# A wavelet, attention and ternary feed-forward tower: image 0's tokens by 0/1 products, and the slots of the attention stage laid out anew with a lead of eight

## The chip, the cores and the metric

The kernel runs on the 8 cores of one Trainium2 chip. Each core has its own four of the 32 images and nothing is exchanged between cores, so all eight run the same program on different data. The metric is the device time of the slowest core in microseconds (us), median of several runs.

## What is computed

For each image (256 x 256, float32):

```
img -> 3 levels of Haar analysis -> details (h, v, d) of each level, and a low band
gates: sigmoid(low . Wa + ba); per level softmax over 3 of (details . Wd + bd)
h  = 3 levels of Haar synthesis of the gated bands            # 256 tokens x 256
xn = (h - mean) / sqrt(var + 1e-5)                            # layer norm 1
k = v = xn @ Wk ; q = xn @ Wq                                 # 16 heads of 16
h  = h + softmax(q k^T * 256^-0.5) v @ Wo + bo
z  = layernorm(layernorm(h)) * gamma + beta
w_q = clip(round(Wf / (mean|Wf| + 1e-5)), -1, 1)
h  = h + clip(z * 128 / max|z|, +-(128 - 1e-5)) @ w_q * (max|z| * mean|Wf| / 128)
```

The maximum max|z| is taken in the kernel over the four images of a core, and everything but a small correction term is float32.

## The kernel before

Names: PE is TensorE, DVE VectorE, ACT ScalarE, POOL GpSimd, SP the engine that only issues DMAs. T = E = 256, H = 16 heads, QC = EC = 2 halves of 128, NI = 4 images. The order of instructions on each engine is written out by hand; engines meet only at semaphores (`x_ok` counts).

**The ramp.** Two images are one group (`img0`, `img1`), laid over the partitions in strips of rows. DVE does the analysis of group 0, the gate products, the softmaxes and the synthesis (`back_rows`, `back_columns`), which leaves `img[0]` with tokens still in strips. Four DMAs (`token_block_in`, two issued by SP and two by ACT) lay them out as `h1` (128 tokens on the partitions) for images 0 and 1. DVE takes mean and variance (`variance1`), POOL the inverse root (`rstd`), DVE `normalised1`; PE transposes `xn`, `project` makes keys and queries. While DVE does the synthesis, PE has nothing to do and multiplies a matrix by the identity (`wake`, counts in `WARM`). The synthesis of group 1 (images 2 and 3) is POOL's, after ACT has scaled each level's bands by the gates (`gate_scale(1, l)`), in slot 0; then four more DMAs on SP (`tokens_in(1)`) and `variance1(2)`, `variance1(3)` on DVE.

**Scores.** The softmax subtracts a maximum per query. So each head's scores are made twice. A *piece* is the first time: PE writes a 256 x 256 block to a bank of PSUM, and DVE takes its row maxima (`negm`). `maxima_rows` transposes the maxima on PE, ACT copies them (`mT`), and SP sends them by DMA into spare rows of `qx` (`max_rows`), so that the second product (`score`) already has the maximum subtracted. ACT takes its exponential to `prob`.

**Slots.** A slot is one image's attention. It has 16 steps h. At each even h PE issues a *burst*: the scores of heads h and h+1 of this image, and two pieces that lie LEAD heads further on, interleaved, four products of 32 rows each side by side. The pieces use two banks of PSUM and the scores two, so a burst waits for DVE's maxima and ACT's exponentials of the burst before. LEAD is 12: the ramp makes 12 pieces, the slots 26 bursts (8, 8, 8 and 2), and the last 12 heads of image 3 come as three bursts of four scores each, without pieces. After a burst come the slot's other products, placed by tables in `Slot` and by h: `values(i, quad)` (probabilities times values, 16 matmul records), `keys_by_token`, `tokens` and `transposes` (4 transposes each), `project` of a later image (two calls for keys, two for queries), `by_token` (output projection), `maxima_rows`. DVE does one piece per h and, behind some of them, one thing more, also at even h, which is between the two pieces of a burst; ACT does the same with its exponentials.

```
    def piece_bank(g):
        return [ps_m[0], ps_m[1], ps_c, ps_s[0]][g % 4] if g < LEAD else ps_m[g % 2]
    def piece_free(g):            # PE, ahead of a piece
        ...
        elif g >= LEAD:
            pe.wait_ge(max_ok, g - 1)
```

**The tail.** After the last burst of four: the last quads of values, image 3's output projection, its norms, the feed-forward products of all images, the core's maximum, a correction, and four output DMAs.

## Time and profile before

| | |
|---|---|
| median of 3 runs | 173.91 us (173.77 to 174.03) |
| the profiled execution's own time | 174.27 us |
| its span on the slowest core (core 6) | 172.2 us (cores: 169.7 to 172.2) |
| granted TensorE clock, mean of the cores | 0.94 to 0.96 |
| PE busy | 123.3 us, 72% of the span |
| DVE busy | 102.8 us, 60% |
| ACT busy | 71.6 us, 42% |
| POOL busy | 27.5 us, 16% |

All rows are of core 6. A row of the timeline is: start, duration, engine, line of the kernel, operation, written<-read, shapes, count of merged instructions, and in brackets the idle time of that engine before it with what ended it. One float32 matmul is two records. The profiled execution's time lies 2.1 us above its span and 0.36 us above the median.

### The profile page before, as it was taken

To read this page: it belongs to the slowest core of one execution; us is meant where nothing else is said; L and a number is where in the kernel's file an instruction comes from. 1 tells how busy PE (TensorE), PEld (TensorE's weight loads), DVE (VectorE), ACT (ScalarE), POOL (GpSimd) and SP (SyncE) were. 2 spreads that over 40 slices of the span, in tenths; PEclk is the share of its full clock that TensorE was granted. 3 is DMA by queue.
4 is the path that set the end of the run, shared out by engine and by line. 5 is a ranking of instruction groups with operands and counts; after the bars stand their busy time and mean duration, and the time that the engine had idled before them with its cause. 6 is when DMAs were issued, how large, how long until landed. Compare 5 with 4: busy or idle time off the path is not lost.

```text
span 172.2 us, 3016 instructions; the slowest of 8 cores (169.7 to 172.2 us)
## 1 busy us (share of the span) xinstructions
PE 123.3 (72%) x1088; PEld 83.5 (49%) x1088; DVE 102.8 (60%) x284; ACT 71.6 (42%) x154; POOL 27.5 (16%) x44
## 2 busy tenths in 40 slices
PE   0001997799946786589969669678789687999890
PEld 0001785566634444246546445345545445577770
DVE  1687997788863424741727625566756453248891
ACT  2000400533747435341865263746364574633250
POOL 5000004000025950250200000001050025001100
PEclk9999999999975569956999999999999999999999
DMA  4997031000000050000000000000000000000015
GB/s 142 221 283 294 3 78 44 0 0 4 2 0 0 6 121 3 2 0 4 2 0 5 0 0 5 1 0 6 0 0 6 0 2 6 0 0 4 0 48 198
DMA packets 4046, 6.40 MB, mean 37 GB/s; under 512 B 512, under 2 KB 2624, under 8 KB 3904
## 3 DMA queue, kind: packets, MB, share of 16 engines
q1 hardware_dynamic: 3488, 5.95, 12.0%
q10 hardware_dynamic: 544, 0.26, 0.7%
q8 instruction: 9, 0.15, 0.4%
q14 instruction: 5, 0.04, 0.1%
HBM read 4.05 MB, written 1.05 MB: 30 GB/s over the span
## 4 chain that ended last, share of the span: by engine, by line
PE 48%; DVE 24%; DMA 9%; ACT 8%; issue 6%; SPq 1%; POOL 1%; DVEq 0%; ACTq 0%
PE ps_s L937 20%; DVE negm L725 13%; DMA gw<-gate_w 6%; PE ps_o L979 5%; PE ps_a L878 5%; DVE prob L573 3%; PE ps_a L870 2%; DMA h<-img 2%; PE ps_m L916 2%; PE ps_m L1092 2%; ACT prob L505 2%; PE ps_b L885 2%; ACT qx L405 2%; ACT kx L430 1%; PE ps_a L893 1%
## 5 line engine op out<-in xcount | busy, mean ns | idle before, releaser
L725 DVE TENSOR_REDUCE negm<-ps_m 128x2 f32<-128x512 f32 x58 | 38.0, 687 | 43.1 <-PE ps_m L916 41.4
L505 ACT ACTIVATE prob<-ps_s 128x512 f32<-128x512 f32 x58 | 32.6, 597 | 45.7 <-PE ps_s L937 40.7
L937 PE MATMUL ps_s<-qx,kx 32*128 32x256 f32 x232 | 36.2, 430 | 21.1 <-DVE negm L725 14.5
L937 PEld LDWEIGHTS ps_s<-qx,kx 32*128 32x128 f32 x232 | 23.5, 203 | 30.8 <-ACT prob L505 16.4
L916 PE MATMUL ps_m<-kp,qx 32*128 32x256 f32 x232 | 36.2, 433 | 1.1 <-ACT qx L405 0.8
L916 PEld LDWEIGHTS ps_m<-kp,qx 32*128 32x128 f32 x232 | 21.9, 203 | 1.9 <-issue 1.9
L979 PE MATMUL ps_o<-prob,vaug 128*32 128x256 f32 x256 | 18.4, 408 | 0.0
L1001 PE MATMUL ps_s<-w_attn,ident 128*128 128x256 f32 x40 | 11.6, 452 | 2.5 <-DVE gate L603 2.3
L878 PE MATMUL ps_a<-xnT,w_attn 128*128 128x256 f32 x32 | 9.9, 457 | 2.7 <-ACT attT L405 1.4
L997 PE MATMUL ps_o<-gpart,blk 128*128 128x10 f32 x4 | 0.9, 289 | 14.6 <-DVE gpart L573 14.6
L1001 PEld LDWEIGHTS ps_s<-w_attn,ident 128*128 128x128 f32 x40 | 9.0, 232 | 4.5 <-issue 2.4
L979 PEld LDWEIGHTS ps_o<-prob,vaug 128*32 128x32 f32 x256 | 6.9, 113 | 8.2 <-issue 5.6
L363 POOL TENSOR_SCALAR rs<-mv 128x2 f32<-128x2 f32 x4 | 0.8, 193 | 55.2 <-DVE mv L757 55.2
L878 PEld LDWEIGHTS ps_a<-xnT,w_attn 128*128 128x128 f32 x32 | 6.8, 225 | 5.4 <-issue 1.8
L573 DVE CUSTOM_DVE_ANT_0 prob<-coef,gw 128x48 f32<-128x48 f32 (+3 forms) x20 | 8.4, 470 | 0.5 <-DMA gw<-gate_w 0.4
L878 PE MATMUL ps_b<-xnT,w_attn 128*128 128x256 f32 x32 | 8.0, 389 | 0.0
L997 PEld LDWEIGHTS ps_o<-gpart,blk 128*128 128x128 f32 x4 | 0.9, 250 | 14.7 <-issue 14.6
L405 ACT ACTIVATE qx<-ps_b,parity 128x512 f32<-128x512 f32 (+1 forms) x10 | 5.5, 600 | 5.6 <-PE ps_b L878 5.6
L405 ACT ACTIVATE oT<-ps_o 128x256 f32<-128x256 f32 x16 | 6.3, 391 | 3.1 <-PE ps_o L979 3.1
L405 ACT ACTIVATE xnT<-ps_a 128x512 f32<-128x512 f32 x3 | 1.8, 604 | 12.7 <-PE ps_a L870 12.7
L430 ACT ACTIVATE kx<-ps_a,parity 128x512 f32<-128x512 f32 (+1 forms) x10 | 6.4, 692 | 0.9 <-DVE kp L628 0.8
L878 PEld LDWEIGHTS ps_b<-xnT,w_attn 128*128 128x128 f32 x32 | 5.8, 190 | 1.7 <-issue 1.0
(156 smaller groups left out, 203.1 us busy)
## 6 DMA issues: line engine op xcount, KB each, us to landing
gw<-gate_w SPq DMA_DIRECT2D x1, 1152.0 KB, 10.1
img<-x SPq DMA_DIRECT2D x2, 512.0 KB, 8.3
out<-prob SPq DMA_DIRECT2D x4, 256.0 KB, 2.1
h<-img SPq DMA_DIRECT2D x6, 128.0 KB, 2.8
w_attn<-attn_w SPq DMA_DIRECT2D x1, 512.0 KB, 12.4
w_ffn<-ffn_w SPq DMA_DIRECT2D x1, 512.0 KB, 12.4
w_rows<-rows SPq DMA_DIRECT2D x1, 384.0 KB, 13.6
gw<-gate_w SPq DMA_DIRECT2D x1, 368.0 KB, 6.6
```

Source lines behind the costliest of these rows:

```text
L405: return act.activation(to, from_, ACT.Copy, scale=scale)
L430: last = act.activation(kx[:, i, here, odd], ps[:, 0:size * T].rearrange("p (f t) -> p f t", f=size), ACT.Identity, bias=parity[:, 1 - odd ...
L505: act.activation(flat(prob[:, h % 8]), score_bank(H * i + h)[:], ACT.Exp, scale=SCALE).then_inc(exp_ok, 1)
L573: done = dve.tensor_tensor_reduce(out=junk[:, start:start + size], in0=data, in1=gw[:, start:start + size], scale=1.0, scalar=0.0, op0=ALU ...
L725: dve.tensor_reduce(negm[:, i % 2, half, :, n % HC], scores, AX.X, ALU.max, negate=True).then_inc(max_ok, 1)
L870: last = pe.transpose(ps[:, e * T + c * P:e * T + (c + 1) * P], tile[:, c, e * P:(e + 1) * P], ident[:])
L878: last = pe.matmul(ps[:, here], w_attn[:, 1 - side, e, f * P:(f + 1) * P], xnT[:, i % 2, e], start=(e == 0), stop=(e == EC - 1))
L885: last = pe.matmul(ps[:, c * E:(c + 1) * E], tileT[:, e, c * P:(c + 1) * P], w[:, e], start=(e == 0), stop=(e == EC - 1))
L916: done = pe.matmul(piece_bank(g)[:, c * T:(c + 1) * T], qx[rows, i, half, odd, c * P:(c + 1) * P], kp[rows, i, half], start=True, stop=True)
L937: done = pe.matmul(score_bank(n)[:, c * T:(c + 1) * T], kx[rows, i, half, odd, c * P:(c + 1) * P], qx[rows, i, half, odd], start=True, sto ...
L979: last = pe.matmul(ps_o[j * 2 * D:(j + 1) * 2 * D, 0:T], vaug[:, i, c, HC * (quad // 2) + 2 * j + quad % 2], prob[:, (4 * quad + j) % 8, c ...
L1001: pe.matmul(ps[:, 0:E], ident[:], w_attn[:, 0, 0], start=True, stop=True)
```

## The change

1. **Image 0's tokens by products.** A 0/1 matrix `spread` is built on DVE at the start. `tokens_by_rows` on PE multiplies it with the strips of `img[0]` (8 products with 32 rows contracted), and image 0's tokens stand in two banks of PSUM. DVE takes variance and normalisation straight from there, ACT copies them to `h1` later. Image 1's still go by DMA. The last synthesis step of DVE is cut in two (`rec_part`), and the counts of `wake` are now 9 and 7 ahead of these products and 5 behind them, with no wait between the 9 and the 7 and none between the 7 and the products.
2. **The ramp's order.** Image 1's analysis is threaded through image 0's norm on DVE, both large gate products go ahead of the first maxima, `LEAD` is 8, image 1's projections leave the ramp.
3. **Slots.** Maxima go by quads of heads (4 rows, one DMA each) instead of halves; projections by half for every image; all side work of DVE and ACT stands at odd h; the projections of image i+1 all stand in slot i; the gates of images 2 and 3 (`gate_scale(1, l)`) are at h = 5, 7, 9 of slot 0 instead of 1, 2, 3; `variance1(2)` and `(3)` at h = 11 and 13 instead of 12 and 14; SP sends the tokens of images 2 and 3 around the maxima of image 1. Slot 0 has extra `wake`s (`WARM_SLOT`). 28 bursts with pieces (8, 8, 8, 4) and two of four scores.

```
-LEAD = 12
+LEAD = 8
+FOURS = H * (NI - 1) + 8
-WARM = (9, 8, 2)
+WARM = (9, 7, 5)
+WARM_SLOT = {0: 1, 8: 1, 10: 2, 12: 1}
```

PE: the products with `spread`, and the ramp's first part.

```
+            def tokens_by_rows():
+
+                rows_per = IP // CB
+                for r in range(RB // QC):
+                    if r % 2 == 0:
+                        pe.wait_ge(rec_part, r // 2 + 1)
+                    for b in range(CB):
+                        rows = slice(b * rows_per, (b + 1) * rows_per)
+                        last = pe.matmul((ps_c, ps_s[1])[b][:, 0:T], spread[rows, r], img[0][rows, r * T:(r + 1) * T],
+                                         start=(r == 0), stop=(r == RB // QC - 1))
+                last.then_inc(tok_ps, 1)
+
             def ramp():
                 gate_sums(0)
                 pe.wait_ge(attn_w_in, 16)
                 pe.wait_ge(gate_ok, 1)
                 wake(WARM[0])
-                pe.wait_ge(rec_ok, 1)
                 wake(WARM[1])
-                pe.wait_ge(var1_ok, 1)
+                tokens_by_rows()
                 wake(WARM[2])
                 pe.wait_ge(xn_ok, 1)
                 transposes(ps_a, xn[:, 0]).then_inc(xnT_ps, 1)
```

DVE: the variance from PSUM, and image 1's analysis around it.

```
+            def variance1_first():
+                dve.wait_ge(tok_ps, 1)
+                for b in range(CB):
+                    for c in range(QC):
+                        last = dve.bn_stats(bn0[:, c, b], tokens_0[b][:, c])
+                link(last)
+                for c in range(QC):
...
                 dve.wait_ge(x_in[1], 16)
-                link(forward(dve, seq, 1, 0))
+                cur, half, even, odd, bands = haar_views(1, 0)
+                dve.tensor_tensor(half[:, 0], cur[:, :, 0], cur[:, :, 1], ALU.add)
+                variance1_first()
+                link(dve.tensor_tensor(half[:, 1], cur[:, :, 0], cur[:, :, 1], ALU.subtract))
+                dve.tensor_tensor(bands[:, 0::2], even, odd, ALU.add)
+                normalised1_first()
+                link(dve.tensor_tensor(bands[:, 1::2], even, odd, ALU.subtract))
                 link(forward(dve, seq, 1, 1))
-                variance1(0)
                 variance1(1)
-                normalised1(0)
+                link(forward(dve, seq, 1, 2))
                 normalised1(1)
-                link(forward(dve, seq, 1, 2))
                 dve.wait_ge(gprod, 1)
                 for n in (9, 6, 7, 8, 3, 4, 5):
                     gate_product(1, n)
                 plain(0, 0, ps_a)
                 gate_product(1, 0)
+                gate_product(1, 1)
```

PE: the maxima of a quad.

```
-            def maxima_rows(i, half, ps):
-                pe.wait_ge(max_ok, H * i + HC * (half + 1))
-                for c in range(QC):
-                    last = pe.transpose(ps[0:HC, c * P:(c + 1) * P], negm[:, i % 2, half, c], ident[:])
+            def maxima_rows(i, q, ps):
+                pe.wait_ge(max_ok, H * i + 4 * (q + 1))
+                for c in range(QC):
+                    last = pe.transpose(ps[0:4, c * P:(c + 1) * P], negm[:, i % 2, q // 2, c, 4 * (q % 2):4 * (q % 2) + 4],
```

ACT in a slot, behind the exponential of h.

```
+                    if h == 3:
+                        if t.s == 0:
+                            gate_exp(1)
+                        max_row(i, 2, ps_c)
                     if h == 5:
-                        max_row(t.img(0), 1, ps_c)
-                    if h == 3 and t.has(-1):
-                        evac_oT(t.img(-1), 3)
+                        evac_oT(i, 0)
+                        if t.has(1):
+                            queries(i + 1, 0, ps_c)
+                        if t.s == 0:
+                            gate_scale(1, 2)
+                    if h == 7:
+                        max_row(i, 3, ps_c)
+                        if t.s == 0:
+                            gate_scale(1, 1)
+                        if t.has(1):
+                            keys(i + 1, 0)
+                    if h == 7 and not t.has(1):
+                        evac_attT(i - 1)
+                    if h == 9:
+                        if t.has(1):
+                            evac_oT(i, 1)
+                        if t.s == 0:
+                            gate_scale(1, 0)
+                        if t.has(1) and t.has(-1):
+                            evac_attT(i - 1)
```

PE in a slot, behind the burst of h (removed lines left out).

```
+                    if h == 0:
+                        if t.has(-1):
+                            values(i - 1, 3)
+                        else:
+                            gate_sums(1)
+                        pe.wait_ge(kp_ok, halves_done(i, 1))
+                        if t.has(-2):
+                            pe.wait_ge(h2_ok, i - 1)
+                        keys_by_token(i)
+                        if t.has(-1) and t.has(1):
+                            pe.wait_ge(mT_ok, quads_done(i, 1))
+                            pe.wait_ge(xn_ok, i + 2)
+                            transposes(ps_c, xn[:, (i + 1) % 2]).then_inc(xnT_ps, 1)
+                    if h == 2:
+                        if t.has(1):
+                            pe.wait_ge(xnT_ok, i + 2)
+                            pe.wait_ge(qx_ok, halves_done(i, 1))
+                            project(i + 1, 0, 0, ps_b)
+                        if t.has(-1):
+                            pe.wait_ge(v_ok, i + 1)
+                            tokens(i - 1, 0, ps_a)
+                        pe.wait_ge(mT_ok, quads_done(i, 1))
+                        maxima_rows(i, 2, ps_c)
                     if h == 4:
+                        values(i, 0)
+                        if t.has(1):
+                            pe.wait_ge(mT_ok, quads_done(i, 2))
+                            project(i + 1, 0, 1, ps_c)
+                        else:
+                            pe.wait_ge(qx_ok, halves_done(i, 1))
+                            tokens(i - 1, 1, ps_b)
+                    if h == 6:
+                        if t.has(1):
+                            if t.has(-1):
+                                pe.wait_ge(att_ok, 2 * (i - 1) + 1)
+                                tokens(i - 1, 1, ps_a)
+                            pe.wait_ge(kp_ok, halves_done(i + 1, 0))
+                            project(i + 1, 1, 0, ps_b)
+                            pe.wait_ge(qx_ok, halves_done(i + 1, 0))
+                        else:
+                            pe.wait_ge(mT_ok, quads_done(i, 2))
+                        maxima_rows(i, 3, ps_c)
+                        if not t.has(1):
+                            heads_by_column(i - 1)
+                    if h == 8 and t.has(1):
+                        values(i, 1)
                         if t.has(-1):
+                            heads_by_column(i - 1)
+                        else:
+                            pe.wait_ge(mean_sum, 1)
+                            pe.wait_ge(mT_ok, quads_done(i, 3))
+                            pe.matmul(ps_c[:, 0:1], ones[:], fs[:, 0:1], start=True, stop=True).then_inc(mean_ps, 1)
+                    if h == 10 and t.has(1):
+                        if t.has(-1):
+                            pe.wait_ge(attT_ok, i)
+                            by_token(ps_a, attT, wo, 0)
+                        if t.has(-2):
+                            pe.wait_ge(kp_ok, halves_done(i + 1, 1))
+                            pe.wait_ge(zb_ok, i - 1)
+                            transposes(ps_b, z[:, (i - 2) % 2]).then_inc(zT_ps, 1)
+                        pe.wait_ge(beta_ok, 1)
+                        pe.wait_ge(mT_ok, quads_done(i, 3))
+                        maxima_rows(i + 1, 0, ps_c)
                     if h == 12 and t.has(1):
+                        values(i, 2)
+                        if t.has(-1):
+                            by_token(ps_a, attT, wo, 1).then_inc(proj_ps, 1)
+                    if h == 14 and t.has(1):
+                        pe.wait_ge(kp_ok, halves_done(i + 1, 1))
+                        if t.has(-2):
+                            pe.wait_ge(zT_ok, i - 1)
+                        project(i + 1, 1, 1, ps_b)
+                        pe.wait_ge(mT_ok, quads_done(i + 1, 0))
+                        maxima_rows(i + 1, 1, ps_c)
+                    if h in WARM_SLOT and t.s == 0:
+                        pe.wait_ge(v_ok, 1)
+                        wake(WARM_SLOT[h], ps_a)
+                    if h == 8 and not t.has(1):
+                        pe.wait_ge(attT_ok, i)
+                        pe.wait_ge(att_ok, 2 * i)
+                        for c in range(QC):
+                            last = by_token(ps_b, attT, wo, c)
+                        last.then_inc(proj_ps, 1)
+                        values(i, 1)
+                        pe.wait_ge(zb_ok, i - 1)
+                        transposes(ps_a, z[:, (i - 2) % 2]).then_inc(zT_ps, 1)
+                    if h == 12 and not t.has(1):
+                        pe.wait_ge(zT_ok, i - 1)
+                        tokens(i, 0, ps_a)
+                        values(i, 2)
+                        for c in range(QC):
+                            feed_forward(0, c)
```

What PE does in the ramp once image 0's gates are known. Before: `L997` is the sum of the gate products, `L1001` are the wakes, `L870` the transposes of image 0's `xn`.

```order
L997 MATMUL ps_o<-gpart,blk 128x10
L1001 MATMUL ps_s<-w_attn,ident 128x256 x19
L870 MATMUL ps_a<-ident,xn 128x128 x4
L1001 MATMUL ps_s<-w_attn,ident 128x256
L878 MATMUL ps_a<-xnT,w_attn 128x256 x2
```

And now (`L1087` wakes, `L1097` the products with `spread`, `L959` the transposes of `xn`):

```order
L1083 MATMUL ps_o<-gpart,blk 128x10
L1087 MATMUL ps_s<-w_attn,ident 128x256 x16
L1097 MATMUL ps_c<-img,spread 128x256
L1097 MATMUL ps_s<-img,spread 128x256
...
L1087 MATMUL ps_s<-w_attn,ident 128x256 x5
L959 MATMUL ps_a<-ident,xn 128x128 x4
```

The eight products stand behind 16 wakes, where before 17 wakes stood ahead of the wait for image 0's variance.

DVE in the ramp, from the end of image 0's synthesis: before, with the analysis of group 1 (`L262` to `L265`) ahead of the variance (`L702`, `L705`) and `xn` (`L713`):

```order
L276 TENSOR_TENSOR img<-sd 128x512
L262 TENSOR_TENSOR sd<-img 128x512
L263 TENSOR_TENSOR sd<-img 128x512
L264 TENSOR_TENSOR coef<-sd 128x2x256
L265 TENSOR_TENSOR coef<-sd 128x2x256
...
L702 BN_STATS bn<-h 128x6 x2
L705 BN_AGGR mv<-bn 128x2 x2
```

And now, with the variance of image 0 (`L754`) second behind the synthesis (`L694`, `L695`):

```order
L694 TENSOR_TENSOR img<-sd 128x256
L695 TENSOR_TENSOR img<-sd 128x256
L701 TENSOR_TENSOR sd<-img 128x512
L754 BN_STATS bn<-ps_c 128x6 x2
L754 BN_STATS bn<-ps_s 128x6 x2
L757 BN_AGGR mv<-bn 128x2 x2
L703 TENSOR_TENSOR sd<-img 128x512
L704 TENSOR_TENSOR coef<-sd 128x2x256
L764 TENSOR_SCALAR xn<-ps_c,mv,rstd 128x128 x2
```

The rest of group 1's analysis, which stood ahead of image 0's variance, now stands behind it.

DVE in slot 0: before, from the mean of the feed-forward weights (`L684`, h = 4) on; `L725` are maxima of pieces, `L702` and `L705` the variances of images 2 and 3:

```order
L684 TENSOR_SCALAR fs<-ps_o 128x1
L725 TENSOR_REDUCE negm<-ps_m 128x2 x8
L702 BN_STATS bn<-h 128x6 x2
L705 BN_AGGR mv<-bn 128x2 x2
L725 TENSOR_REDUCE negm<-ps_m 128x2
L713 TENSOR_SCALAR xn<-h,mv,rstd 128x256 x2
```

And now, from the same instruction (`L731`, h = 9; maxima `L794`, variances `L771`, `L774`):

```order
L731 TENSOR_SCALAR fs<-ps_c 128x1
L794 TENSOR_REDUCE negm<-ps_m 128x2 x2
L771 BN_STATS bn<-h 128x6 x2
L774 BN_AGGR mv<-bn 128x2 x2
L794 TENSOR_REDUCE negm<-ps_m 128x2 x2
L771 BN_STATS bn<-h 128x6 x2
```

The variance of image 2 came behind 13 pieces of slot 0 and comes behind 12; what it needs was scaled by ACT at h = 1 to 3 and now is at h = 5 to 9, as ACT's rows in slot 0 show. Before (`L505` exponentials, `L405` with `coef` the scaling, 16, 64 and 256 elements for levels 2, 1, 0):

```order
L505 ACTIVATE prob<-ps_s 128x512
L405 ACTIVATE coef<-coef,gate 128x16 x4
L505 ACTIVATE prob<-ps_s 128x512
L405 ACTIVATE coef<-coef,gate 128x64 x3
L505 ACTIVATE prob<-ps_s 128x512
L405 ACTIVATE coef<-coef,gate 128x256 x3
```

And now (`L518` exponentials, `L423` scaling and other copies, `L443` keys):

```order
L423 ACTIVATE qx<-ps_c,parity 128x256 x2
L423 ACTIVATE coef<-coef,gate 128x16 x4
L518 ACTIVATE prob<-ps_s 128x512 x2
L423 ACTIVATE mT<-ps_c 4x256
L423 ACTIVATE coef<-coef,gate 128x64 x3
L443 ACTIVATE kx<-kp,parity 128x256 x2
L518 ACTIVATE prob<-ps_s 128x512 x2
L423 ACTIVATE oT<-ps_o 128x256
L423 ACTIVATE coef<-coef,gate 128x256 x3
```

A whole burst with its side work now lies between one level's scaling and the next.

## Rows read from the trace of the kernel before

**Rows 1.** The page: span, and PE's busy time.

```profile
span 172.2 us, 3016 instructions; the slowest of 8 cores (169.7 to 172.2 us)
PE 123.3 (72%) x1088; PEld 83.5 (49%) x1088; DVE 102.8 (60%) x284; ACT 71.6 (42%) x154; POOL 27.5 (16%) x44
```

**Rows 2.** Waits of DVE: who waited for whom, us, times, longest.

```profile
DVE negm L725 <- PE ps_m L916: 41.4, 25, 6.0
```

**Rows 3.** Stretches: ramp, slots 0 to 3, tail: busy us by engine, clock.

```profile
0.00:46.10 46.10, 26.19 (x142) 20.02 (x143) 35.91 (x128) 10.92 (x23) 4.34 (x12) 1.00 0.35 100
46.10:79.85 33.75, 23.78 (x198) 14.14 (x198) 14.83 (x39) 15.19 (x38) 13.20 (x19) 0.70 0.08 17
79.85:109.97 30.12, 24.29 (x249) 15.99 (x249) 16.42 (x34) 17.00 (x34) 1.28 (x1) 0.99 0.01 2
109.97:133.27 23.30, 18.30 (x225) 11.54 (x225) 14.16 (x31) 11.63 (x25) 3.44 (x4) 1.00 0.01 2
133.27:147.94 14.67, 11.41 (x136) 7.08 (x135) 6.67 (x18) 8.66 (x18) 3.44 (x4) 1.00 0.01 2
147.94:172.20 24.26, 19.32 (x143) 14.74 (x142) 14.79 (x37) 8.22 (x17) 1.78 (x4) 1.00 0.12 44
```

**Rows 4.** Timeline of slot 2: two bursts and the maxima between, side products.

```profile
112.63 0.48 PE L937 MATMUL ps_s<-qx,kx 32*128 32x256 f32 x2 [1.51 <-DVE negm L725]
113.85 1.29 DVE L725 TENSOR_REDUCE negm<-ps_m 128x2 f32<-128x512 f32 x2 [1.37 <-PE ps_m L916]
115.28 0.48 PE L937 MATMUL ps_s<-qx,kx 32*128 32x256 f32 x2 [0.51 <-DVE negm L725]
...
119.01 1.07 PE L979 MATMUL ps_o<-prob,vaug 128*32 128x256 f32 x16
120.01 0.66 PE L987 MATMUL ps_b<-ident,oT 128*128 128x128 f32 x4
```

**Rows 5.** Timeline of PE: projections in slot 1, full and half clock.

```profile
81.07 1.99 PE L878 MATMUL ps_b<-xnT,w_attn 128*128 128x256 f32 x8
76.14 3.78 PE L878 MATMUL ps_a<-xnT,w_attn 128*128 128x256 f32 x8 [0.69 <-ACT xnT L405]
```

**Rows 6.** PE in the ramp: the wakes; two stretches of them.

```profile
17.53 9.87 PE L1001 MATMUL ps_s<-w_attn,ident 128*128 128x256 f32 x34 [2.31 <-DVE gate L603]
17.50:22.50 5.00, 4.97 (x13) 1.00 0.00 0
22.50:27.50 5.00, 4.89 (x23) 1.00 0.48 105
```

**Rows 7.** DVE in the ramp: synthesis ends, image 0's `xn`, its keys.

```profile
21.86 0.69 DVE L276 TENSOR_TENSOR img<-sd 128x512 f32<-128x512 f32 x1
28.66 0.73 DVE L713 TENSOR_SCALAR xn<-h,mv,rstd 128x256 f32<-128x256 f32 x2 [0.22 <-POOL rstd L353]
32.31 0.42 DVE L628 COPY kp<-ps_a 128x256 f32<-128x256 f32 x1
```

**Rows 8.** Images 2 and 3 in slot 0: ACT, POOL, SP, and DMA landing.

```profile
53.48 1.29 ACT L405 ACTIVATE coef<-coef,gate 128x256 f32<-128x256 f32 x3
55.15 1.26 POOL L269 TENSOR_TENSOR sd<-coef 128x512 f32<-128x512 f32 x1
60.24 2.70 SPq L304 DMA_DIRECT2D h<-img  x4
DMA to landing us min/median/max: 2.7/2.9/3.8
```

**Rows 9.** Bursts of PE behind its longer idle times.

```profile
49.72 0.80 PE L937 MATMUL ps_s<-qx,kx 32*128 32x256 f32 x2 [2.47 <-DVE negm L725]
71.81 0.48 PE L937 MATMUL ps_s<-qx,kx 32*128 32x256 f32 x2 [2.12 <-DVE negm L725]
98.00 0.48 PE L937 MATMUL ps_s<-qx,kx 32*128 32x256 f32 x2 [1.65 <-DVE negm L725]
```

**Rows 10.** The second burst of four scores.

```profile
143.30 0.48 PE L937 MATMUL ps_s<-qx,kx 32*128 32x256 f32 x2 [1.30 <-DMA qx<-mT]
```

429 lines of the change are left out of this document (190 added, 239 removed).

## The prediction

> **What bounds the kernel now.** I read the page first: PE is busy 72% of a 172.2 us span [rows 1], so it is not full, and no other engine is. The waits of DVE come next: its maxima waited 41.4 us for pieces, in 25 waits [rows 2]. The timeline of slot 2 shows why. A burst starts at 112.63, DVE starts its two maxima 1.22 later, needs 1.28 for both, and the next burst follows at 115.28 [rows 4]. A period is 2.65 us and neither engine can shorten it alone. Beside it PE has 2.65 - 1.07 = 1.6 us free and DVE 1.4. What exceeds that lengthens the period.
>
> The stretches [rows 3] show where more than the period is spent. 26 bursts would take 69 us. The three slots and two bursts took about 92: slot 2 23.30 us for 8 bursts (21.2 at least), slot 1 30.12, slot 0 33.75, with a mean granted clock of 0.70. So slots 0 and 1 are the slack. The ramp takes 46.1 us with DVE busy 35.9, and is bound by DVE.
>
> **The ramp.** Image 0's `xn` began at 28.66, after a synthesis that ended at 22.55 [rows 7]. By DMA the tokens took the time between. The products need only the synthesis, but stand behind 16 wakes on PE, and a wake doesn't end early. Before, 34 records of wakes ran from 17.53 for 9.87 us without a gap: 13 in the first 5 us, 23 in the next 5 [rows 6]. That is 0.38 us a record and then 0.22, though the granted clock reads 1.00 in both. So 32 records end at 17.53 + 9.3 = **26.8**, not when the synthesis ends. The fast records are the last ones, so the end moves little with the count.
>
> The products themselves have no row. The nearest are a burst's: 8 products of 32 rows, four side by side, in 1.07 us [rows 4]. Here two stand side by side, so 4 x 0.43 = 1.7 us is my value (each product two records at 0.21, from half of 1.99 us for 8 projection records, less latency [rows 5]). One after the other would be 3.4, all hidden 1.0. By the Trainium skill, page TensorEngine Tiling (Array Packing), section Tiling Modes, different tiles run in parallel but a change of mode drains the array; the first half gives the 1.7 and the second would add a pause I don't price. Tokens are then ready at 28.6.
>
> DVE reaches `variance1_first` 0.75 us after 22.6, at 23.3, and waits 5.3 us there with all the rest of group 1's analysis behind it. From 28.6: four statistics of 128 columns, 1.0 us (between 0.8 and the 1.5 of four of 256); aggregates 0.3; POOL's root 1.1, in which DVE does two analysis steps of 0.61 each; four normalisations 1.0. `xn` is done at 32.3, against 29.4 before. Then on DVE: rest of the analysis 0.6 + 1.0 + 0.6, image 1's variance 1.0, a wait for POOL 0.5, `xn` 0.75, seven gate products 1.3: keys of image 0 are copied at **38.2** instead of 32.31 [rows 7]. ACT's copy of the tokens (0.8) is hidden behind PE's transposes but for 0.2, and that behind DVE. Building `spread` lies ahead of x's arrival; uncovered it would be under 2.4 us (six times the 0.4 of a small copy).
>
> From 38.2: copy 0.35, two large gate products 1.75, four maxima 2.4, a copy 0.35, maxima to rows and four pieces 1.4, four maxima 2.5, `maxima_rows` and two wakes 1.2. The first burst starts at **48.0** instead of 46.1 [rows 3], although four pieces fewer are made. So +1.9.
>
> **Slot 0.** LEAD 8 makes a new wait. `maxima_rows` at h = 2, 6, 10, 14 needs the pieces of the burst just issued, so PE waits there until 2.5 us after the burst's start, transposes 0.3, and the period is 2.85. Behind that wait stands the next burst, which waits for the same maxima anyway: the price is 0.2 to 0.3, four times a slot. DVE's and ACT's side work at odd h lies beside PE's burst up to about 1.4 us and costs nothing there.
>
> By PE's sums, and ACT's where the gate scaling pushes the exponentials back, the bursts of slot 0 follow each other after 3.5, 2.85, 3.15, 2.95, 3.3, 3.75 us. The burst of h = 12 is issued 19.5 us in. But DVE, at h = 11, waits for image 2's tokens. ACT ends scaling level 0 behind the exponentials of h = 9, 4.85 us after burst 8 (1.25 for the scaling [rows 8]). POOL's last level took from 55.15 to 60.21, 5.05 us. SP then issues two DMAs of 0.67 each, and the last lands 2.9 after its issue [rows 8]: 3.6. Together the tokens stand 13.5 us after burst 8, and DVE wants them 5.8 us after it. **DVE waits 7.7 us**, PE about 6, then variance 1.05 and two maxima 1.3: the burst of h = 14 comes 16.0 us after burst 8, not 10. Image 3's tokens are in time. Without ACT's delays the wait is still 6.8. [...]
>
> PE's idle time costs clock too. Behind idle times of 2.47 and 2.12 us [rows 9] the kernel before ran at half clock: projections of 8 records took 3.78 us instead of 1.99 [rows 5]. Behind 1.65 it didn't. So burst 14 runs at half clock, 4.3 instead of 2.85, and 0.5 more falls on slot 1. Slot 0 is 12.45 + 16.0 + 4.3 = **32.7** (before 33.75).
>
> **Slots 1 to 3.** PE's sums by kind: burst 1.07, values 1.0, a projection or output call 0.92, four transposes 0.63 [rows 4, 5]. h = 0 has burst, values and two sets of transposes, 3.3; h = 4 and 12 burst, values, projection, 3.0; h = 2, 6, 10, 14 2.85 to 2.9; h = 8 2.75: 23.6 us. With the 0.5, slot 1 is 24.1 and slot 2 23.6. The same sums give 22.9 for slot 2 of before against 23.30 measured, so I add 0.4 to each slot, 1.6 in all. Before, 30.12 and 23.30 [rows 3]: **-6.0 and +0.3**. The gain in slot 1 is its real source: the projections of two images and the ternary weights no longer meet in one slot, and the clock holds. Slot 3 has four bursts, 2.75 + 2.85 + 2.75 + 3.5 = 11.8, then 4.55 from one burst of four to the other (scores 1.07, output projection 1.85, values 1.0, transposes 0.63). That is 16.35 instead of 14.67, +1.7; the 1.30 us that PE waited for the maxima's DMA [rows 10] is gone, since its row of maxima comes a whole burst earlier. The tail loses one set of transposes (0.45): 23.8 for 24.26.
>
> **Sum.** 48.0 + 32.7 + 24.1 + 23.6 + 16.35 + 23.8 = 168.6, plus 1.6 = 170.2 us of span, 2.0 under 172.2. The profiled execution took 174.27, 0.36 over the median. So 173.91 - 2.0 = **171.9 us**. A measurement of this kernel tells about 0.2%, 0.35 us.
>
> **Rivals.**
> *The clock falls at the start of slot 0* (slower). By my times PE idles 2.3 us before the last maxima of the ramp, between the 2.12 and 2.47 behind which the clock fell, with only 1.1 us of small work before the first burst. At half clock the first three bursts cost 5.2, 4.35 and about 5 instead of 3.5, 2.85 and 3.15: +4.4, giving 176.3. Against it: the wakes in slot 0, and no such fall in the ramp of before, where PE was busier. It decides if that idle time passes about 2.1 us. 0.25.
> *It falls inside the ramp*, where PE idles 1.5, 1.2 and 1.1 us in a row: pieces and projections of image 0 double, partly behind DVE, +2.2, 174.1. 0.10.
> *The slots are longer than the sums* (slower): other waits between ACT, PE and DVE as in slot 1 of before. Two us more a slot in two slots is +4, 175.9. 0.08.
> *The ramp keeps its promise*: were the clock up sooner and the products done when the synthesis is, the first burst would start at 42.6 and the time be 166.5. Against it: the 34 records without gap. 0.07.
> *The tokens of images 2 and 3 are not late*, or DVE's wait is mostly absorbed: 6 us less, 166. It would need POOL's 5 us to start before h = 9. 0.05.
> *My sum*, 169.5 to 173.5 by the bounds (products -0.7 to +1.7, statistics and allowance about 1 each way): 0.45.
>
> **Numbers.** Faster: my sum but for its upper edge (0.42), the two early cases (0.12), a little of the ramp's fall: 0.57. Slower: the clock at slot 0 (0.25), the longer slots (0.08), edges: 0.34. Same 0.09. The range for 8 in 10 leaves out half of each end: 167.0 to 176.6.
>
> **What would show it.** Right: DVE's statistics from `ps_c` wait about 5 us for PE's products, which start near 27; the first burst near 48; DVE's statistics at h = 11 of slot 0 wait 7 to 8 us for the DMA `h<-img`, PE's burst 14 comes 9 us behind burst 12, half clock follows; slots 1 and 2 take 24 us each at full clock, with PE waiting 0.2 to 0.3 us for maxima four times a slot; no wait for `qx<-mT` between the last two bursts of four. Wrong: a clock under 1.0 from 46 us on, a first burst before 45 or after 50, or slots 1 and 2 over 26.

## The result

The changed kernel takes **180.76 us** (median, 180.71 to 180.91) beside 173.84 us (173.56 to 174.03) for the kernel before on the same chip: ratio 1.0401 (1.0385 to 1.0418), 6.9 us slower. The prediction was 171.9 us, in a range of 167.0 to 176.6: it has the wrong sign, and the time lies outside. Ratios, here and below, are of fast executions alone (those in which no die of the chip ran longer at a lower clock), while medians are of all, so that the two can differ a little.

The page of the profile after (core 3, the slowest, from which the rows of after below are too; the others' spans are 174.6 to 177.3 us, the clocks 0.94 to 0.96):

```profile
span 178.7 us, 3181 instructions; the slowest of 8 cores (174.6 to 178.7 us)
PE 133.4 (75%) x1140; PEld 88.2 (49%) x1140; DVE 105.1 (59%) x299; ACT 79.4 (44%) x176; POOL 28.2 (16%) x44
PEclk9999999995899999965589999999999999999999
```

Beside [rows 1], PE is busy 10 us longer. The stretches, cut at bursts as in [rows 3] (start:end, length, busy us of PE, PEld, DVE, ACT and POOL, granted clock, DMA share, GB/s):

```profile
0.00:52.06 52.06, 28.18 (x132) 21.01 (x133) 35.11 (x132) 9.63 (x22) 5.07 (x12) 0.93 0.30 83
52.06:86.12 34.06, 23.50 (x219) 14.00 (x219) 15.60 (x43) 17.65 (x44) 13.21 (x19) 0.86 0.08 17
86.12:113.71 27.59, 25.24 (x244) 15.29 (x245) 16.16 (x36) 16.90 (x36) 1.27 (x1) 0.92 0.01 2
113.71:139.20 25.49, 23.64 (x248) 14.83 (x249) 15.12 (x33) 17.45 (x37) 3.44 (x4) 1.00 0.01 2
139.20:155.94 16.74, 13.91 (x161) 8.75 (x161) 9.76 (x23) 9.55 (x20) 3.43 (x4) 1.00 0.01 2
155.94:178.70 22.76, 18.89 (x139) 14.31 (x138) 13.35 (x34) 8.23 (x17) 1.77 (x4) 1.00 0.13 47
```

| us | before | predicted (0.4 added to each slot) | after | after less predicted |
|---|---|---|---|---|
| ramp | 46.10 | 48.0 | 52.06 | +4.1 |
| slot 0 | 33.75 | 33.1 | 34.06 | +1.0 |
| slot 1 | 30.12 | 24.5 | 27.59 | +3.1 |
| slot 2 | 23.30 | 24.0 | 25.49 | +1.5 |
| slot 3 | 14.67 | 16.75 | 16.74 | 0.0 |
| tail | 24.26 | 23.8 | 22.76 | -1.0 |
| span | 172.2 | 170.2 | 178.7 | +8.5 |

**The ramp.** The timeline, in order of time. It answers to [rows 6] and [rows 7]:

```profile
26.79 0.48 PE L1097 MATMUL ps_c<-img,spread 32*128 32x256 f32 x1
26.79 0.48 PE L1097 MATMUL ps_s<-img,spread 32*128 32x256 f32 x1
...
28.83 0.50 DVE L754 BATCH_NORM_STATS2 bn<-ps_c 128x6 f32<-128x128 f32 x2 [5.72 <-PE ps_s L1097]
...
33.34 0.65 PE L959 MATMUL ps_a<-ident,xn 128*128 128x128 f32 x4 [2.20 <-DVE xn L764]
...
38.01 0.66 PE L959 MATMUL ps_s<-ident,xn 128*128 128x128 f32 x4 [1.33 <-DVE xn L782]
...
39.19 0.42 DVE L670 COPY kp<-ps_a 128x256 f32<-128x256 f32 x1
40.08 0.80 PE L1004 MATMUL ps_m<-kp,qx 32*128 32x256 f32 x2 [1.41 <-DVE kp L670]
...
43.11 1.91 PE L966 MATMUL ps_a<-xnT,w_attn 128*128 128x256 f32 x4
...
50.89 0.38 PE L987 MATMUL ps_s<-ident,negm 128*4 128x128 f32 x2 [2.02 <-DVE negm L794]
```

The products start at 26.79, behind the wakes, and end at 28.8; DVE waits 5.72 us for them (4.8 to 6.3 on the other cores). Up to the copy of the keys (39.19, predicted 38.2) the ramp is 1.0 us late. Then the pieces have records of 0.80 instead of 0.48 us. The granted clock fell from 1.00 to 0.50 between 39 and 40 us, among PE's idle times of 2.20, 1.33 and 1.41 us. The projection of four records takes 1.91 instead of 1.13, and from the keys to the first burst it takes 12.9 us instead of 9.8.

**Slot 0 and what follows it.** The one long wait, from the waits of DVE (who waited for whom, us, times, longest), and the three bursts behind it, from the timeline:

```profile
DVE bn L771 <- DMA h<-img: 7.6, 1, 7.6
```

```profile
80.58 0.80 PE L1023 MATMUL ps_s<-qx,kx 32*128 32x256 f32 x2 [5.82 <-DVE negm L794]
...
86.12 0.80 PE L1023 MATMUL ps_s<-qx,kx 32*128 32x256 f32 x2 [1.02 <-ACT qx L423]
...
91.26 0.48 PE L1023 MATMUL ps_s<-qx,kx 32*128 32x256 f32 x2
```

From 80.58 to 91.26 two periods take 5.54 and 5.14 us, with records of 0.80. The first of them takes 5.2 to 5.5 us on all eight cores, the second 5.1 on cores 3, 5, 6 and 7, and 3.10 on the other four, where full clock was back by then.

**Slot 2** shows a slot with nothing but its own work. Its eight periods are 3.10, 3.24, 3.14, 3.32, 2.66, 3.24, 3.14 and 3.65 us; before, four in a row were 2.66, 2.65, 2.66 and 3.34. The row of maxima between two bursts:

```profile
116.81 0.48 PE L1023 MATMUL ps_s<-qx,kx 32*128 32x256 f32 x2
...
117.89 1.13 PE L966 MATMUL ps_b<-xnT,w_attn 128*128 128x256 f32 x4
118.06 1.29 DVE L794 TENSOR_REDUCE negm<-ps_m 128x2 f32<-128x512 f32 x2 [1.20 <-PE ps_m L1004]
118.85 0.60 PE L1073 MATMUL ps_a<-ident,oT 128*128 128x128 f32 x4
119.50 0.38 PE L987 MATMUL ps_c<-ident,negm 128*4 128x128 f32 x2
120.05 0.48 PE L1023 MATMUL ps_s<-qx,kx 32*128 32x256 f32 x2 [0.17 <-issue]
...
121.12 0.59 PEld L1065 LDWEIGHTS ps_o<-prob,vaug 128*32 128x32 f32 x16 [0.33 <-issue]
...
122.12 0.73 PEld L966 LDWEIGHTS ps_c<-xnT,w_attn 128*128 128x128 f32 x4 [0.41 <-issue]
...
138.23 0.38 PE L987 MATMUL ps_c<-ident,negm 128*4 128x128 f32 x2 [0.48 <-DVE negm L794]
139.20 0.48 PE L1023 MATMUL ps_s<-qx,kx 32*128 32x256 f32 x2 [0.59 <-ACT qx L423]
```

PE is busy 23.64 of the slot's 25.49 us. Up to the burst at 120.05 (and likewise at h = 6 and 10) it waits for nobody: DVE's maxima end at 119.35, PE comes to their transposes at 119.50, and the next burst follows 0.55 us later, of which 0.17 is a pause. In the last period, h = 14, it does wait: 0.48 us for DVE's maxima, and 0.59 for ACT's copy of the next image's queries. By the Trainium skill, page TensorEngine Tiling (Array Packing), section Tiling Modes, TensorE drains when the tiling mode changes. The trace agrees: the weight loads (PEld) pause for 0.33 us between the burst's tiles of 32 rows and those of 32 columns for values, and for 0.41 between those and the projection's whole array.

### The profile page after: what moved, and what is told of

Its sections match the earlier page's. It is cut to its first block, busy times and chain, and to the rows that moved or that the text cites. A ratio compares the mean times of both kernels' runs of the same rounds, so it can differ in the third digit from the quotient of the medians.

```text
span 178.7 us, 3181 instructions; the slowest of 8 cores (174.6 to 178.7 us)
## 1 busy us (share of the span) xinstructions
PE 133.4 (75%) x1140; PEld 88.2 (49%) x1140; DVE 105.1 (59%) x299; ACT 79.4 (44%) x176; POOL 28.2 (16%) x44
## 4 chain that ended last, share of the span: by engine, by line
PE 61%; DVE 13%; DMA 7%; issue 6%; ACT 5%; POOL 4%; SPq 1%; DVEq 0%; POOLq 0%
PE ps_s L1023 17%; PE ps_o L1065 8%; DVE negm L794 6%; DMA gw<-gate_w 5%; PE ps_s L1087 5%; PE ps_b L966 4%; PE ps_m L1004 3%; DVE prob L617 2%; PE ps_c L987 2%; PE ps_m L1245 2%; PE ps_c L966 2%; PE ps_a L972 2%; ACT prob L518 2%; PE ps_a L959 2%; DMA h<-img 2%
## 5 line engine op out<-in xcount | busy, mean ns | idle before, releaser
L794 DVE TENSOR_REDUCE negm<-ps_m 128x2 f32<-128x512 f32 x60 | 38.7, 688 | 39.3 <-PE ps_m L1004 35.8
L518 ACT ACTIVATE prob<-ps_s 128x512 f32<-128x512 f32 x60 | 32.5, 593 | 27.9 <-PE ps_s L1023 27.0
L1023 PEld LDWEIGHTS ps_s<-qx,kx 32*128 32x128 f32 x240 | 22.6, 193 | 18.5 <-issue 17.6
L1087 PE MATMUL ps_s<-w_attn,ident 128*128 128x256 f32 x44 | 12.6, 451 | 2.3 <-DVE gate L647 2.3
L966 PE MATMUL ps_b<-xnT,w_attn 128*128 128x256 f32 x44 | 13.6, 438 | 0.0
L1087 PEld LDWEIGHTS ps_s<-w_attn,ident 128*128 128x128 f32 x44 | 9.9, 232 | 4.4 <-issue 2.7
L987 PE MATMUL ps_c<-ident,negm 128*4 128x128 f32 x28 | 5.6, 281 | 6.8 <-DVE negm L794 6.6
L966 PEld LDWEIGHTS ps_b<-xnT,w_attn 128*128 128x128 f32 x44 | 8.7, 215 | 3.7 <-issue 2.0
L375 POOL TENSOR_TENSOR h<-h,w_rows 128x512 f32<-128x512 f32 x4 | 5.0, 1268 | 26.4 <-DVE xn L782 26.4
L423 ACT ACTIVATE qx<-ps_b,parity 128x256 f32<-128x256 f32 x10 | 4.2, 471 | 10.3 <-PE ps_b L966 10.3
L423 ACT ACTIVATE mT<-ps_c 4x256 f32<-4x256 f32 x14 | 5.2, 371 | 8.1 <-PE ps_c L987 8.0
L443 ACT ACTIVATE kx<-kp,parity 128x256 f32<-128x256 f32 x16 | 8.6, 587 | 0.0
L423 ACT ACTIVATE oT<-ps_o 128x256 f32<-128x256 f32 x16 | 6.2, 384 | 4.0 <-PE ps_o L1065 4.0
```

Source lines behind the costliest of these rows:

```text
L375: pool.tensor_tensor(h1[:, i], h1[:, i], bo_v, ALU.add).then_inc(bo_ok, 1)
L423: return act.activation(to, from_, ACT.Copy, scale=scale)
L443: last = act.activation(kx[:, i, f, odd], kp[:, i, f], ACT.Identity, bias=parity[:, 1 - odd:2 - odd], scale=parity[:, odd:odd + 1])
L518: act.activation(flat(prob[:, h % 8]), score_bank(H * i + h)[:], ACT.Exp, scale=SCALE).then_inc(exp_ok, 1)
L794: dve.tensor_reduce(negm[:, i % 2, half, :, n % HC], scores, AX.X, ALU.max, negate=True).then_inc(max_ok, 1)
L966: last = pe.matmul(ps[:, 0:T], w_attn[:, 1 - side, e, f * P:(f + 1) * P], xnT[:, i % 2, e], start=(e == 0), stop=(e == EC - 1))
```

## The experiments

These are eleven kernels, in three sets and in this order (the expectations count them by it). Ratios are to the kernel before, run beside them. Where a time is given as so much under or over that of another kernel, it is the difference of the two ratios in us, since the sets ran on different chips. Line numbers differ a little between them.

**Fewer wakes** (e1_warm).

```
-WARM = (9, 7, 5)
+WARM = (9, 0, 9)
```

> The 7 wakes of the middle group are left out, so the products of image 0's tokens stand behind 9 wakes instead of 16, and 9 instead of 5 wakes follow them. Theory A (DVE's wait of 5.7 us for ps_s from the products, in the ramp, is on the path): 9 wakes end near 17.2 + 18 x 0.3 = 22.6 to 23.4 us, the products end near 25, the wait shrinks to about 1.5 to 2 us, the first burst starts at 47 to 49 instead of 52.06, and the time falls by 3 to 5 us, to 176 to 178. Theory B (the ramp is bound by what DVE does later, or the clock is lost for want of the wakes): the first burst stays over 51 and the time within 1 us of 180.8.

Measured 177.94 us, ratio 1.0164 (1.0075 to 1.0254), against 1.0401: 4 us less, with an interval of 1.6 us each way. DVE waits 1.6 to 2.9 us, and the first burst starts between 45.7 and 46.9 on seven cores. What was won is more than the wait: in the changed kernel the clock falls in the ramp on all eight cores, here on one (core 7, whose first burst comes at 48.58). The run changed two things: the products are earlier, and the four more wakes behind them fill the idle time of 2.20 us ahead of `xn`, so it doesn't tell the two apart. Theory A holds. But the same program now differs from core to core at the start of slot 0. Core 0 and core 3, timeline of PE:

```profile
44.56 0.38 PE L987 MATMUL ps_s<-ident,negm 128*4 128x128 f32 x2 [1.99 <-DVE negm L794]
45.73 0.48 PE L1023 MATMUL ps_s<-qx,kx 32*128 32x256 f32 x2
...
49.22 0.48 PE L1023 MATMUL ps_s<-qx,kx 32*128 32x256 f32 x2
```

```profile
45.38 0.38 PE L987 MATMUL ps_s<-ident,negm 128*4 128x128 f32 x2 [1.99 <-DVE negm L794]
...
46.86 0.80 PE L1023 MATMUL ps_s<-qx,kx 32*128 32x256 f32 x2
...
52.32 0.80 PE L1023 MATMUL ps_s<-qx,kx 32*128 32x256 f32 x2
```

Behind the same idle time of 1.99 us the clock held on core 0 and fell on core 3. There the first two periods are 5.46 and 4.31 us instead of 3.49 and 3.27. Every execution of this kernel spreads like that: the cores' spans lie between 169.5 and 176.2 us.

**Tokens by transfer again** (e2_dma): part 1 undone, and with it DVE's order and the wakes of the ramp; the new slots kept.

```
-wake(WARM[0]); wake(WARM[1]); tokens_by_rows(); wake(WARM[2])
+wake(9); pe.wait_ge(rec_part, 2); wake(8); pe.wait_ge(var1_ok, 1); wake(2)
-(DVE: first half step, statistics from ps_c/ps_s, rest of the analysis)
+(DVE: two analysis levels, then the statistics of h1, as before)
+tokens_in(0, 0)
```

> The first part of the change is undone: image 0's tokens come by transfer again, wakes and DVE's order in the ramp are those of the kernel before, and the new slots stay as they are. Theory A (the ramp's loss of 6 us is the products' and the clock's behind them): the first burst starts at 46 or 47, with LEAD 8 perhaps at 45, the time falls by 5 to 7 us, to 174 to 176, and the slots take what they took. Theory B (the ramp's loss belongs to LEAD 8, to keys made from kp and to the new order of maxima): the first burst stays near 50 and the time falls by 2 us at most.

Measured 174.50 us, ratio 0.9955 (0.9906 to 1.0004), 7.7 us under the changed kernel. The first burst starts between 42.4 and 44.7, earlier than either theory had it. Theory A holds, and more: without part 1 the new ramp is about 2 us *shorter* than that of before (first bursts at 45.2 to 46.2), since it makes four pieces fewer. The first period is 3.48 on core 1 and 3.95 to 5.32 on the seven others: the clock again.

**Images 2 and 3 never late** (e3_h1).

```
+for b in range(CB): sp.dma_start(h1[:, g * GI + i, ...], x[g, first:...])   # ahead of slot 0
```

> Images 2 and 3 take their tokens straight from the input, early in the ramp, instead of from the gated synthesis (the synthesis is still computed, its result is left out of the tokens), so that DVE's statistics at h = 11 of slot 0 never wait for a transfer. Theory A (the wait of 7.6 us for h<-img, with PE's wait of 5.8 and the half clock behind it, is what slot 0 is long by): burst 14 comes some 5 us behind burst 12 instead of 8.6 and at full clock, slot 0 falls from 34.1 to about 26 and slot 1 by 1.5 to 2.5, so the time falls by 8 to 10 us, to 171 to 173. Theory B (DVE's later work or ACT's gate scaling is late anyway): it falls by less than 4.

This kernel leaves the gated synthesis out of the tokens of images 2 and 3, so it computes something else and only prices the wait. Measured 171.64 us, ratio 0.9861 (0.9830 to 0.9891): 9.4 us under the changed kernel. Slots 0, 1 and 2 of its slowest core:

```profile
52.05:78.45 26.40, 21.43 (x219) 12.76 (x219) 15.25 (x42) 17.80 (x44) 11.23 (x18) 1.00 0.01 2
78.45:104.16 25.71, 23.21 (x244) 14.33 (x245) 16.60 (x38) 16.96 (x36) 3.22 (x3) 1.00 0.01 2
104.16:129.66 25.50, 23.64 (x249) 14.84 (x249) 15.12 (x33) 17.45 (x37) 3.44 (x4) 1.00 0.01 2
```

Slot 0 loses 7.7 us, slot 1 1.9, slot 2 nothing. Theory A holds. With the clock at 1.00 a new slot takes 25.5 us.

**The maxima behind the next burst** (e4_max).

```
-(h = 2, 6, 10, 14)  maxima_rows(...)          # ahead of the next burst
+(h = 4, 8, 12, 0)   burst(i, h); maxima_rows(...)
```

> Each slot's transposes of maxima stand behind the next burst on PE instead of ahead of it. Theory A (the wait for fresh maxima delays the burst behind it by 0.65 us, not by the 0.2 to 0.3 of the prediction): periods of 3.2 to 3.3 fall to 2.7 to 2.9 at h = 2, 6, 10, 14, each slot loses up to 2 us, slot 2 comes to 23.5 to 24.2 instead of 25.5, and the time falls by 4 to 6 us, to 175 to 177. Theory B (those periods are set by the maxima of DVE plus PE's other work in the same slot, so moving the transposes only moves the wait, or ACT's row then comes too late for the scores): slot 2 stays over 25 and the time within 1 us.

Measured 182.96 us, ratio 1.0513 (1.0457 to 1.0569): 2 us **slower** than the changed kernel, as neither theory had it. Slot 2 has the periods 3.41, 2.69, 3.45, 2.68, 3.91, 2.65, 3.45, 3.66. Those of h = 2, 6 and 10 lost 0.55 to 0.64 as said, but h = 14 stayed at 3.66, h = 0, 4 and 12 took 0.31 more, and h = 8 took 1.25 more:

```profile
129.02 0.38 PE L987 MATMUL ps_c<-ident,negm 128*4 128x128 f32 x2
...
129.44 0.37 ACT L423 ACTIVATE mT<-ps_c 4x256 f32<-4x256 f32 x1 [1.93 <-PE ps_c L987]
129.72 1.08 ACT L443 ACTIVATE kx<-kp,parity 128x256 f32<-128x256 f32 x2
130.70 1.05 ACT L518 ACTIVATE prob<-ps_s 128x512 f32<-128x512 f32 x2
...
131.85 0.48 PE L1023 MATMUL ps_s<-qx,kx 32*128 32x256 f32 x2 [0.86 <-ACT prob L518]
```

ACT waits for the row and makes the keys before it comes to the exponentials, and the burst behind waits for those. Between the last two bursts of four it lost 1.3 us more (5.90 instead of 4.59), and burst 14 of slot 0 came 9.8 us behind burst 12 instead of 8.6.

**Clock kept at the end of the ramp** (e5_keep), on e2_dma.

```
 first_pieces(4)
-wake(1, ps_o)
+wake(5, ps_o)
 pe.wait_ge(mT_ok, 1)
 maxima_rows(0, 1, ps_s[1])
```

> Image 0's tokens by transfer as in the second run, and four more wakes (0.43 us each at full clock) ahead of the last transposes of maxima in the ramp, where PE stood idle for 1.99 us. In the second run the clock had fallen behind that idle time on some cores (first two periods 5.20 and 4.46 us on core 0) and not on others (3.48 and 3.24 on core 1). Theory A (that idle time is what decides it): no core shows a period over 3.6 at h = 0 and 2, all eight spans lie within 167 to 169 but for the waits after, the median falls from 174.5 to 170.5 to 172. Theory B (the clock at slot 0's start follows something else than this idle time): some cores still show 5.2 and 4.4, and the median stays at 173 to 175.

Measured 172.05 us, ratio 0.9909 (0.9881 to 0.9937). The clock reads 1.00 on all eight cores from 28 to 52 us, the first periods are 3.48 and 3.24 on every core, and the spans are 167.2 to 169.2. Over all executions the cores lie between 166.9 and 170.2 us, in e2_dma between 166.8 and 173.2. Theory A holds for the clock, as nothing but the idle time was changed. What it wins in time isn't settled: by the ratios 0.8 us, with intervals that overlap.

**Gates one burst earlier** (e6_gates), on the changed kernel.

```
-(h = 3) gate_exp(1)   (h = 5, 7, 9) gate_scale(1, 2), (1, 1), (1, 0)
+(h = 1) gate_exp(1)   (h = 3, 5, 7) gate_scale(1, 2), (1, 1), (1, 0)
-(DVE, h = 3) plain(i + 1, 0, ps_b); gate_values(1)
+(DVE, h = 3) gate_values(1); plain(i + 1, 0, ps_b)
```

> The kernel after, with the gates of images 2 and 3 one burst earlier (exponential at h = 1, scaling at h = 3, 5 and 7, gate values on DVE ahead of the copy of the keys). Theory A (the wait for h<-img is set by the chain gates, scaling, GpSimd's last level, transfer): it falls from 7.6 to 4 to 5 us, burst 14 comes 5.5 us behind burst 12 instead of 8.6, and the time falls by 3 us to 177.5 to 178.5, the half clock behind it staying. Theory B (the scaling merely pushes ACT's exponentials back): bursts 4 to 12 lengthen by as much as is won and the time stays within 1 us.

Measured 176.78 us, ratio 1.0183 (1.0125 to 1.0241): 3.8 us less. DVE's wait for `h<-img` is 4.2 us instead of 7.6, and burst 14 comes 5.2 us behind burst 12 on every core instead of 8.6. Theory A holds. That 3.8 us were won, not 3 (the interval is 1 us each way), fits that behind the shorter idle time (2.4 us) the clock held on five of eight cores.

**The stall filled with wakes** (e7_fill), on the changed kernel.

```
-WARM_SLOT = {0: 1, 8: 1, 10: 2, 12: 1}
+WARM_SLOT = {0: 1, 8: 1, 10: 2, 12: 13}
```

> The kernel after, with 12 more wakes behind values at h = 12 of slot 0, which fill 5.2 of the 5.8 us that PE idles there. The wait itself stays. Theory A (the half clock behind the stall is of its own a cost): the bursts of h = 14 and of slot 1's h = 0 take 3.6 and 3.1 us instead of 5.54 and 5.14, the time falls by 3 to 4 us, to 177 to 178, and the idle of 1.0 us for ACT's queries is gone too. Theory B (those two periods are bound by DVE's statistics, normalisation and ACT behind the stall): they shorten by less than 1 us in all.

Measured 177.49 us, ratio 1.0217 (1.0191 to 1.0243): 3.2 us less. Burst 14 still comes 8.5 us behind burst 12, and the next two periods are 3.66 and 3.10 us. Theory A holds: the half clock behind the stall costs 3.2 us by itself.

**Transfer, wakes and early gates together** (e8_both): e5_keep with the gates of e6_gates and image 2's statistics moved on.

```
-(h = 11, slot 0) variance1(2)   (h = 13, slot 0) variance1(3)
+(h = 13, slot 0) variance1(2)   (h = 1, slot 1)  variance1(3)
```

> Image 0's tokens by transfer, five wakes ahead of the last maxima of the ramp, the gates one burst earlier, and image 2's statistics at h = 13 of slot 0 instead of h = 11, image 3's at h = 1 of slot 1. Theory A (the losses are separate and add): the wait for h<-img falls to 0 to 1.5 us, slot 0 to 26 to 28, no half clock behind it, the first burst at 43, slots 1 and 2 at 25.5 as before, and the time is 162 to 165, 9 to 12 under the kernel before. Theory B (the slots are bound otherwise once the stall is gone, and the scaling delays ACT): slot 0 takes over 30 and the time is over 167.

Measured **163.55 us**, ratio 0.9412 (0.9372 to 0.9452), 10 us under the kernel before. DVE's row in the timeline, and then the stretches of the ramp's second half, slot 0 and slot 1:

```profile
66.70 0.75 DVE L763 BATCH_NORM_STATS2 bn<-h 128x6 f32<-128x256 f32 x2 [0.27 <-DMA h<-img]
```

```profile
23.00:43.50 20.50, 17.35 (x102) 12.85 (x101) 17.11 (x54) 5.35 (x12) 1.85 (x4) 1.00 0.12 27
43.50:70.25 26.75, 21.50 (x219) 12.81 (x219) 14.79 (x39) 18.11 (x44) 11.02 (x16) 1.00 0.11 22
70.25:95.92 25.67, 23.20 (x245) 14.34 (x245) 17.05 (x40) 16.98 (x36) 3.43 (x4) 1.00 0.01 2
```

Theory A holds: the wait is 0.27 us, slot 0 takes 26.75 us, and the clock is 1.00 throughout on this core and 0.996 to 1.00 in the mean of the others.

**The maxima late, ACT mended** (e9_late): e8_both with the order of e4_max in slots 0 to 2, and on ACT

```
-(h = 7) max_row(i, 3, ps_c); keys(i + 1, 0)
+(h = 7) max_row(i, 3, ps_c)   (h = 9, behind the exponentials) keys(i + 1, 0)
```

> The eighth run's kernel with the transposes of maxima behind the next burst in slots 0 to 2, as in the fourth run, but with ACT's keys of h = 7 moved behind the exponentials of h = 8 and 9, and slot 3 left as it was. The fourth run had shortened the periods of h = 2, 6, 10 and 14 by 0.55 to 0.65 us, lengthened those of h = 0, 4 and 12 by 0.31, and that of h = 8 by 1.25. Theory A (the 1.25 came from ACT, whose copy of the maxima and keys stood ahead of the exponentials): h = 8 takes 3.0 to 3.2 instead of 2.66, each slot falls from 25.5 to about 24.4, and the time from 163.55 to 160.5 to 161.5. Theory B (the transposes cost PE what they cost wherever they stand): slots stay within 0.5 us of 25.5 and the time at 163 to 165.

Measured 163.66 us, ratio 0.9425 (0.9398 to 0.9453), the same as e8_both. In slot 2 the period of h = 8 is 2.98 us, so the 1.25 did come from ACT. Yet slot 2 is 25.42 us, where the changed kernel had 25.49 (slot 2, and the burst after it):

```profile
97.02:122.44 25.42, 23.37 (x248) 14.67 (x249) 15.11 (x33) 16.35 (x37) 3.44 (x4) 1.00 0.01 2
```

```profile
122.44 0.48 PE L1014 MATMUL ps_s<-qx,kx 32*128 32x256 f32 x2 [1.45 <-ACT qx L422]
```

Theory B holds for the length. PE is busy 92 to 93% of the slot either way: behind a burst a set of transposes still takes 0.31 us, and four of them take back what h = 2, 6 and 10 give. But PE's own work isn't all of it. The period of h = 14 is 3.65 us with and without transposes, and the time that these took there is now part of a wait of 1.45 us for ACT's copy of the queries. In slot 0 DVE now waits 2.5 us for `h<-img` where it waited 0.3, and on five cores the first period of slot 1 takes 4.9 to 5.0 us instead of 3.4, so the time alone doesn't say what the order is worth.

**Products again, on the best kernel** (e10_prod: e8_both with part 1 as changed and `WARM = (9, 0, 9)`; e11_order: the same, with another order on DVE).

```
-half step; variance1_first(); half steps; normalised1_first(); ...; forward(1, 1); variance1(1); forward(1, 2); normalised1(1)
+forward(1, 0); forward(1, 1); variance1_first(); variance1(1); normalised1_first(); normalised1(1); forward(1, 2)
```

> The eighth run's kernel with image 0's tokens by products again, behind 9 wakes, in the changed kernel's order on DVE. Theory A (behind 9 wakes the products are ready when the synthesis is, but DVE's order, which waits for them with the whole analysis of group 1 behind it, loses what is left): the first burst starts at 45.5 to 46.5 instead of 43.3, at full clock, and the time is 166 to 167. Theory B (the loss at the first part was the wakes' and the clock's alone): the first burst at 43 to 44 and the time at 163.5 to 164.5.

> As the run before it, but DVE does the two large steps of group 1's analysis first and the statistics from the products behind them, as in the kernel before. Theory A (DVE bounds the ramp, so tokens that come earlier than DVE wants them win nothing, and the order of the changed kernel lost the 2 to 3 us): DVE waits under 0.3 us for the products, the first burst starts at 43 to 43.8, and the time is 163.3 to 164.5, the same as by transfer. Theory B (the products win over the transfer once nothing stands ahead of them): the first burst before 42.3 and the time under 162.8. Theory C (the four statistics and four normalisations of 128 columns, and ACT's copies, cost what the transfer did not): the first burst after 44.5 and the time over 165.

Measured 168.28 us, 0.9679 (0.9617 to 0.9741), and 165.98 us, 0.9552 (0.9522 to 0.9582). In e10_prod DVE waits 3.2 us for the products; the first burst starts between 45.4 and 46.7 on six cores and at 48.95 and 49.59 on two, where the clock fell in the ramp. In e11_order DVE doesn't wait for them (core 0):

```profile
24.05 0.37 PE L1093 MATMUL ps_s<-img,spread 32*128 32x256 f32 x1
...
25.20 0.28 DVE L269 TENSOR_TENSOR coef<-sd 128x128 f32<-128x128 f32 x1
25.51 0.50 DVE L750 BATCH_NORM_STATS2 bn<-ps_c 128x6 f32<-128x128 f32 x2
25.93 0.48 DVE L750 BATCH_NORM_STATS2 bn<-ps_s 128x6 f32<-128x128 f32 x2
```

The first burst is at 43.2 to 44.2, where e8_both has 42.4 to 43.5. Theory A holds for the ramp of both (DVE's order is 2 to 3 us of it, and tokens that come before DVE is free win nothing). It misses the time by 1.3 and 1.5 us: by the ratios e11_order is 2.4 us over e8_both. Some 0.7 us of that stand in the first burst. Behind it, four cores have 4.4 to 4.6 us instead of 3.65 at h = 14, and three of these then 4.6 to 4.7 instead of 3.10 at half clock. On core 6 DVE had waited 1.83 us there for `h<-img`, on core 0 0.32. SP issued that transfer 19.8 us behind the first burst on both, so the chain ahead of it was not late; from issue to DVE's statistics it took 5.0 us on core 6 and 3.5 on core 0. What made the transfer itself longer is open.

## Where the prediction failed

**The sign failed on three terms**, the ramp, slot 1 and slot 2, which make 8.7 of the 8.5 us that the sum was short (slot 0 and the tail nearly cancel). By cause, the clock took about 5 us more than the sum had for it (2.4 in the ramp, 1.2 in burst 14, 1.4 in slot 1), the slots' own length 3.2 (slots 1 and 2), and the ramp's other terms 1.7; the rest of slot 0 and the tail gave 1.3 back.

*The ramp, 48.0, measured 52.06.* The mechanism was read rightly up to the tokens: 32 records of wakes, products at 26.8 (26.79), two side by side in 1.7 us (2.0), a wait of 5.3 us on DVE (5.72). The step that failed is that the sum priced the ramp at full clock and left the fall to the rival "It falls inside the ramp", put at 0.10 and +2.2 us. It happened on all eight cores of the profiled run. Its price was near: from the copy of the keys to the first burst it takes 10.3 to 10.5 us on the nine cores of e1_warm and e10_prod whose clock held up to there, and 12.87 on core 3, so the fall cost 2.4 us. The other 0.7 is the sum's own (9.8 for 10.5), and 1.0 was lost ahead of the keys: `xn` began 1.9 us behind the aggregates, where 1.1 to 1.2 was the forecast, and its four normalisations took 1.4 instead of 1.0. The prediction had the three idle times as 1.5, 1.2 and 1.1 us; they were 2.20, 1.33 and 1.41. It counted only the part of DVE's lateness that reached the first burst, not what PE's idling does to the clock on the way. And it called the ramp's price +1.9: the first burst stands at 48.6 to 52.1 in the changed kernel and at 42.4 to 44.7 in e2_dma, in the time 7.7 us. LEAD 8 by itself makes the ramp shorter, and this gain covered part of the loss in the sum.

*"The clock falls at the start of slot 0"*, 0.25 and +4.4. On core 3 it did not. On the seven others the fall was split: 10.9 to 11.9 us from the keys to the first burst, and then a first period of 4.2 to 4.5 us instead of 3.48, 0.7 to 1.0 more. In e1_warm, where it fell fully, it cost 3.0 us in two periods, not 4.4 in three. The place was right, but not "about 2.1 us" as what decides it: 1.99 us gave either clock. A wake of 0.43 us five times is all that it takes to hold it (e5_keep).

*Slot 1, 24.5, measured 27.59.* Two steps failed. The prediction let the half clock behind the stall take burst 14 and 0.5 us more. Burst 14 took 5.54, not 4.3, and on four cores the fall lasted through the whole period of h = 0 (5.14 instead of 3.10). Without it slot 1 takes 25.7 (e3_h1, e8_both), so it cost slot 1 1.9 us. e7_fill prices the two periods at 3.2 us; the prediction had 1.95 (4.3 - 2.85, and 0.5). The other 1.7 is the slot's own length, 25.7 instead of 24.0, as in slot 2. This is the rival "The slots are longer than the sums", put at 0.08.

*Slot 2, 24.0, measured 25.49.* The step is "the price is 0.2 to 0.3, four times a slot". The periods with a row of maxima are 3.24, 3.32, 3.24 and 3.65 instead of 2.85 to 2.9, some 2 us over in all, and the other four are right in their sum. The prediction read them as a wait for DVE. At h = 2, 6 and 10 there is no such wait: a set of transposes holds PE for 0.55 to 0.64 us up to the next burst, and that is what e4_max took out of these periods; its four sets gave 0.31 each back at h = 0, 4, 8 and 12. At h = 14 there is a wait, for DVE and then for ACT's copy of the queries (1.07 us in all), and moving the transposes left that period at 3.65. The wait for ACT is in no term of the sum. Before, h = 14 of slot 2 took 3.58 too, so this part isn't new; the allowance of 0.4 a slot was too small for what is.

*Slot 0*, 33.1 for 34.06: the wait of 7.7 us for `h<-img` (7.6), burst 14 9 us behind burst 12 (8.6) and the clock behind it were as forecast, and e3_h1 and e6_gates show their cause. This is the largest single loss of the new layout: 9.4 us with its aftermath. *Slot 3* (16.35 plus the allowance) is right in its sum, in part by luck: its period with a row of maxima took 3.39, not 2.85, and the allowance covered it. The 4.55 between the last bursts of four (4.59) was as forecast, without the wait of [rows 10]. No run tells why the tail gained 1.5 us instead of 0.5.

The rivals that pulled the forecast down fell with the rest. "The ramp keeps its promise" was tried in e11_order, where the products are done between 24.0 and 25.5: the first burst comes at 43.2 to 44.2, but no earlier than by transfer.

## What to carry to other kernels

An engine that waits longer ahead of a chain of small steps opens idle times all along PE; price the clock at each of them, not only the delay at the end. Before an input is made earlier, look at whether its consumer is free to take it: here DVE was not, and putting the wait ahead of work that it could have done meanwhile cost 2 to 3 us of the ramp (e10_prod beside e11_order); in the better order the shortcut was still no gain. And when side work is dealt evenly, a chain that runs across it (gates, scaling, GpSimd, transfer) has to be moved by its due time, for the even slots of 25.5 us were worth nothing until image 2's tokens were in time.

## What the runs showed of the chip

The same idle time gives either clock. In e1_warm PE stood idle 1.99 us before the same instruction on core 0, where the granted clock stayed at 1.00, and on core 3, where it went to 0.50; five wakes of 0.43 us there took the choice away on all eight cores of e5_keep. A stall has two prices, its length and the clock: 12 wakes that do nothing made the kernel 3.2 us faster. How long a fall lasts differs as well: behind the same stall of 5.8 us full clock was back by the next burst, 5.2 to 5.4 us later, on four cores, and on the four others only some 10 us after the stall.
